# First attention: key stack in two fp32r products, probability tiles summed on GpSimd, reciprocals through DRAM

## What was changed

The key stack's fp32 product becomes two fp32r products: the 64 key latents are stored as a high and a low part on 128 partitions, the folded weights too, and the bias leaves the product and is added by the two instructions that split the result. The set-up and the preparation stage make these parts. The ones products over every tile of exponentials go: GpSimd adds the four key tiles of each head into one, and one product with ones for each group of four heads follows. The sums are copied once (the row sums stand repeated on 32 partitions), stored to DRAM, fetched as 128x16, inverted, stored and spread over the partitions again by four transfers. The blank-row transfers move from GpSimd's queue to SyncE's.

```diff
-    C.gt = keep.sb("gt", [KKW, HA, P])
+    C.gt_high = keep.sb("gt_high", [P, HA, P], F32R)
+    C.gt_low = keep.sb("gt_low", [KD, HA, P], F32R)
+    C.bias_k = keep.sb("bias_k", [P, HA])
+    C.bias_k_lo = keep.sb("bias_k_lo", [P, HA])
     C.wvo = keep.sb("wvo", [P, DK, D])
     C.bias_o = keep.sb("bias_o", [P, D])
     C.wc = keep.sb("wc", [P, DK, P])
-    C.wkk = keep.sb("wkk", [P, DK, KKW])
+    C.wkk = keep.sb("wkk", [P, DK, P])
     C.bias_c = keep.sb("bias_c", [P, 1])
-    C.bias_kk = keep.sb("bias_kk", [KKW, 1])
+    C.bias_kk = keep.sb("bias_kk", [P, 1])
+    C.lo_kk = keep.sb("lo_kk", [P, 1])
...
             for a, z in blocks:
                 load(C.wc[:, :, a:z], T["W_DQ"].rearrange("(k p) n -> p k n", p=P))
                 load(C.bias_c[a:z, :], column("b_DQ"))
-            load(C.wkk[:, :, 0:DC], T["W_DKV"].rearrange("(k p) n -> p k n", p=P))
-            load(C.wkk[:, :, DC:DC + DR], T["W_KR"].rearrange("(k p) n -> p k n", p=P))
-            load(C.bias_kk[0:DC, :], column("b_DKV"))
-            load(C.bias_kk[DC:DC + DR, :], column("b_KR"))
+            for a in (0, KD):
+                load(C.wkk[:, :, a:a + DC], T["W_DKV"].rearrange("(k p) n -> p k n", p=P))
+                load(C.wkk[:, :, a + DC:a + KD], T["W_KR"].rearrange("(k p) n -> p k n", p=P))
+                load(C.bias_kk[a:a + DC, :], column("b_DKV"))
+                load(C.bias_kk[a + DC:a + KD, :], column("b_KR"))
             eng.wait_ge(loaded, loads)
...
-            eng.memset(C.gt[KKW - 1:KKW, :, ROW_M:ROW_M + 2], 1.0)
+            eng.memset(gt[KD:KKW, :, ROW_M:ROW_M + 2], 1.0).then_inc(one_row, 1)
+            eng.tensor_copy(C.gt_high[0:KD, :, :], gt[0:KD, :, :]).then_inc(one_row, 1)
+            eng.wait_ge(one_row, 4)
+            eng.tensor_copy(C.gt_high[KD:P, :, :], C.gt_high[0:KD, :, :].bitcast(F32))
+            eng.tensor_tensor(C.gt_low[:], gt[0:KD, :, :], C.gt_high[0:KD, :, :].bitcast(F32), ALU.subtract)
+            eng.wait_ge(bias_psum, 1)
+            eng.tensor_copy(C.bias_k[:], pqr[:, 0, 0:HA]).then_inc(one_row, 1)
+            eng.wait_ge(one_row, 5)
+            eng.tensor_scalar(C.bias_k_lo[:], C.bias_k[:], C.lo_k[:, 0:1], None, ALU.mult)
...
+            eng.wait_ge(one_row, 3)
+            for h in range(HA):
+                ins = eng.matmul(pqr[:, 0, h:h + 1], gt[:, h, :], C.ident[0:KKW, KD:KKW], start=True, stop=True)
+            ins.then_inc(bias_psum, 1)
...
-                    eng.wait_ge(kk_ready, x.n + 1)
-                    eng.tensor_scalar(L.kk[:, x.n, :], kk[:], 1.0, None, ALU.mult)
+                    eng.wait_ge(kk_high, x.n + 1)
+                    eng.scalar_tensor_tensor(L.kk[:, x.n, :], khi[:].bitcast(F32), C.lo_kk[:, 0:1], kk[:], ALU.mult, ALU.add)
...
-                    eng.tensor_scalar(L.vt[:, x.n, :, 0:DC], p_vt[:, :, 0:DC], 1.0, None, ALU.mult).then_inc(kept, 1)
+                    eng.tensor_scalar(L.vt[:, x.n, :, :], p_vt[:, :, 0:DC], 1.0, None, ALU.mult).then_inc(kept, 1)
...
                 eng.activation(kk[:], p_kk[:], ACT.Identity, bias=C.bias_kk[:, 0:1]).then_inc(kk_ready, 1)
+                eng.wait_ge(kk_ready, b + 1)
+                eng.activation(khi[:], kk[:], ACT.Copy).then_inc(kk_high, 1)
...
-    SHIFT, WEIGH, COPY, NORM = 5, 6, 6, 10
+    SHIFT, WEIGH = 5, 6
+    ONES, COPY, SUMS, FETCH, INVERT, SPREAD, NORM = 9, 9, 10, 11, 12, 13, 15
...
-        @block.gpsimd
-        def _(eng):
-            blank_rows(eng, blank, blank_ready)
-            eng.dma_start(T["xs"][TOKENS:TOKENS + CAP, :].rearrange("(i p) d -> p i d", p=P), blank[:, :, 0:D]).then_inc(blank_stored, 16)
-            with eng.Fori(0, E) as e:
-                wait_apart(eng, C, exp_done, e * (NA // E) * QT)
-                eng.dma_start(T["xe"].rearrange("(e i p) d -> e p i d", i=CT, p=P)[e], blank[:]).then_inc(blank_stored, 16)
-            eng.wait_ge(blank_stored, 16 * (E + 1))
...
+        @block.gpsimd
+        def _(eng):
+            blank_rows(eng, blank, blank_ready)
+
+            def add(x, t, h):
+                eng.wait_ge(exp_done, four(x) * 16 + (t * FOUR + h + 1))
+                if t == 1:
+                    if h == 0:
+                        wait(eng, ones_done, four(x))
+                    left = pt[0][:, h, :]
+                else:
+                    eng.wait_ge(added_done, four(x) * 12 + ((t - 2) * FOUR + h + 1))
+                    left = added[:, h, :]
+                eng.tensor_tensor(added[:, h, :], left, pt[t % 2][:, h, :], ALU.add).then_inc(added_done, 1)
+
+            def slot(u, item):
+                to_add, t = stepped(item, u, SHIFT)
+                if to_add and t:
+                    for h in range(FOUR):
+                        add(to_add, t, h)
+
+            pipeline(eng, NA, R, NORM, slot)
+
         @block.sync
         def _(eng):
-            def loads(turn):
-                for p in range(R):
-                    c, h = p // HA, p % HA
-                    b = turn * 2 + c
-                    if h == 0:
-                        wait_apart(eng, C, k_psum, b * HA - HA)
-                        eng.dma_start(kk[c][:], L.kk[:, b, :]).then_inc(kk_loaded[c], 16)
-                        wait_apart(eng, C, s_psum, (b * HA - HA) * QT)
-                        eng.dma_start(cmb[c][:].bitcast(F32), L.cm[:, b, :].bitcast(F32)).then_inc(cmb_loaded[c], 16)
-                    if h == 2:
-                        wait_apart(eng, C, ones_done, b * HA - HA)
-                        eng.dma_start(vt[c][:], L.vt[:, b, :, :]).then_inc(vt_loaded[c], 16)
-                    wait_apart(eng, C, t_psum, (turn * (R // FOUR) + p // FOUR) * 16 - 19 + h % FOUR)
-                    eng.dma_start(cm[p % RB][0:ROW_KB, :].bitcast(F32), L.cm[0:ROW_KB, b, :].bitcast(F32)).then_inc(cm_loaded[p % RB], 16)
-
-            loads(0)
-            with eng.Fori(1, B // 2) as turn:
-                loads(turn)
+            eng.wait_ge(blank_ready, 2)
+            eng.dma_start(T["xs"][TOKENS:TOKENS + CAP, :].rearrange("(i p) d -> p i d", p=P), blank[:, :, 0:D]).then_inc(blank_stored, 16)
+
+            def loads(x):
+                c, h, b = x.p // HA, x.p % HA, x.turn * 2 + x.p // HA
+                if h == 0:
+                    wait_apart(eng, C, k_psum, b * HA - HA)
+                    eng.dma_start(kk[c][:].bitcast(F32), L.kk[:, b, :].bitcast(F32)).then_inc(kk_loaded[c], 16)
+                    wait_apart(eng, C, s_psum, (b * HA - HA) * QT)
+                    eng.dma_start(cmb[c][:].bitcast(F32), L.cm[:, b, :].bitcast(F32)).then_inc(cmb_loaded[c], 16)
+                if h == 2:
+                    wait_apart(eng, C, values_done, b * HA - HA)
+                    eng.dma_start(vt[c][:], L.vt[:, b, :, :]).then_inc(vt_loaded[c], 16)
+                wait_apart(eng, C, t_psum, four(x) * 16 - 19 + h % FOUR)
+                eng.dma_start(cm[x.p % RB][0:ROW_KB, :].bitcast(F32), L.cm[0:ROW_KB, b, :].bitcast(F32)).then_inc(cm_loaded[x.p % RB], 16)
+
+            def fetched(x):
+                wait_apart(eng, C, sums_ready, four(x) + 1)
+                eng.dma_start(T["sums"][four(x)], sums[0:P:DC, :]).then_inc(sums_stored, 16)
+                wait_apart(eng, C, sums_stored, four(x) * 16 + 16)
+                wait_apart(eng, C, rec_done, four(x))
+                wait_apart(eng, C, recs_stored, four(x) * 16)
+                eng.dma_start(rec[:], T["sums"].rearrange("f h (r c) -> f (h r) c", r=DC)[four(x)]).then_inc(sums_fetched, 16)
+
+            def spread_over(x):
+                wait_apart(eng, C, rec_done, four(x) + 1)
+                eng.dma_start(T["recs"].rearrange("f h (r c) -> f (h r) c", r=DC)[four(x)], rec[:]).then_inc(recs_stored, 16)
+                wait_apart(eng, C, recs_stored, four(x) * 16 + 16)
+                wait_apart(eng, C, u_done, four(x))
+                for h in range(FOUR):
+                    eng.dma_start(spread[h * DC:(h + 1) * DC, :], T["recs"][four(x), h:h + 1, :].to_broadcast([DC, S])).then_inc(recs_spread, 16)
+
+            def slot(u, item):
+                if x := item(0):
+                    loads(x)
+                    if x.p % 2 == 0:
+                        eng.dma_start(T["xe"].rearrange("(e i p) d -> e p i d", i=CT, p=P)[x.turn * (R // 2) + x.p // 2], blank[:]).then_inc(blank_stored, 16)
+                if (x := item(FETCH)) and u % FOUR == FETCH % FOUR:
+                    fetched(x)
+                if (x := item(SPREAD)) and u % FOUR == SPREAD % FOUR:
+                    spread_over(x)
+
+            pipeline(eng, NA, R, NORM, slot)
...
-                eng.matmul(p_k[:], C.gt[:, x.p % HA, :], kk[c][:], start=True, stop=True).then_inc(k_psum, 1)
+                eng.matmul(p_k[:], C.gt_high[:, x.p % HA, :], kk[c][:], start=True, stop=False)
+                eng.matmul(p_k[:], C.gt_low[:, x.p % HA, :], kk[c][0:KD, :], start=False, stop=True).then_inc(k_psum, 1)
...
-            def weighted(x, t, out, columns, copied, done):
+            def weighted(x, t):
                 if t == 0:
```

(159 more changed lines are left out.)

## The computation

```python
c_q = h_t @ W_DQ + b_DQ
c_kv = h_t @ W_DKV + b_DKV
q_c = (c_q @ W_UQ + b_UQ) ...; k_c = (c_kv @ W_UK + b_UK) ...; v_c = (c_kv @ W_UV + b_UV) ...
q_r = (c_q @ W_QR + b_QR) ...; k_r = (h_t @ W_KR + b_KR)[:, None, :, :]     # shared by the 8 heads
scores = einsum('bhsd,bhtd->bhst', concat([q_c, q_r]), concat([k_c, k_r])) / sqrt(160)
o = einsum('bhst,bhtd->bhsd', softmax(scores), v_c)
x = x + o.transpose(0, 2, 1, 3).reshape(b, s, 1024) @ W_O + b_O             # b=8, s=512, 8 heads
```

## Where the time went without the edit

| | us |
|---|---|
| time, median of 3 runs | 2820.56 (2815.92 to 2823.27) |
| the profiled execution: time | 2818.6 |
| the profiled execution: span of the trace | 2817.0 |
| TensorE busy, whole span | 2400.0 (85%) |
| VectorE busy, whole span | 1662.7 (59%) |
| ScalarE busy, whole span | 1340.5 (48%) |
| GpSimd busy, whole span | 1284.9 (46%) |
| mean granted TensorE clock | 0.935 |

### One profiled run, no edit

How to read it: one execution, slowest core, us unless ns; L and a number is a source line. 1 busy time by engine, 2 the same in 40 slices (tenths; PEclk the granted TensorE clock), 3 DMA queues, 4 the chain that set the end, 5 groups by cost and what they waited for, 6 DMA issues and landing times. The chain is left out here.

```text
span 2817.0 us, 49907 instructions
## 1 busy us (share of the span) xinstructions
PE 2400.0 (85%) x15468; PEld 1782.0 (63%) x15468; DVE 1662.7 (59%) x3647; ACT 1340.5 (48%) x3215; POOL 1284.9 (46%) x1358
## 2 busy tenths in 40 slices
PE   4799999676399999669999999999978984999993
PEld 2343333454299999646666666666656764999993
DVE  3678887688355555346656665666537773555551
ACT  1367776111155555435665665656611112565551
POOL 0100000256557888723333333333404553878885
PEclk8789999788699999879999999999989996999996
DMA  3123332133468777721111111111134534787775
GB/s 92 58 91 122 108 119 88 65 128 114 148 144 184 162 178 164 142 82 48 52 55 46 51 51 56 49 47 51 58 110 143 164 125 149 163 180 163 169 172 101
DMA packets 214969, 309.17 MB, mean 110 GB/s; under 512 B 19644, under 2 KB 170111, under 8 KB 214680
## 3 DMA queue, kind: packets, MB, share of 16 engines
q1 hardware_dynamic: 144872, 177.44, 20.2%
q0 software_dynamic: 69808, 127.64, 19.6%
q10 hardware_dynamic: 128, 2.10, 0.2%
HBM read 133.84 MB, written 157.19 MB: 103 GB/s over the span
## 5 line engine op out<-in xcount | busy, mean ns | idle before, releaser
L1507 POOL TENSOR_SCALAR hb_pr<-hb_pr,hb_rec 128x128 f32<-128x128 f32 (+3 forms) x512 | 262.4, 529 | 426.2 <-DVE hb_rec L1699 426.2
L1650 ACT ACTIVATE hb_pr<-hb_p_s,hb_nmax 128x128 f32<-128x128 f32 (+3 forms) x512 | 265.0, 524 | 221.5 <-DVE hb_nmax L1695 221.5
L1355 POOL DMA_INDIRECT token_rows<-ea_y,ea_token x160 | 260.7, 1629 | 90.1 <-issue 50.8
L1355 POOL DMA_INDIRECT token_rows<-eb_y,eb_token x160 | 261.4, 1633 | 87.7 <-issue 48.1
L1695 DVE TENSOR_REDUCE hb_nmax<-hb_p_s 128x2 f32<-128x256 f32 (+3 forms) x256 | 204.4, 820 | 12.0 <-issue 5.2
L1586 PE MATMUL hb_p_t<-k_ident,hb_pr 128*128 128x128 f32 x1280 | 179.2, 279 | 29.0 <-POOL hb_pr L1507 20.5
L758 DVE TENSOR_REDUCE ha_nmax<-ha_p_s 128x1 f32<-128x512 f32 x256 | 174.9, 690 | 47.3 <-PE ha_p_s L620 40.7
L696 ACT ACTIVATE ha_pt<-ha_p_t 128x512 f32<-128x512 f32 x256 | 146.4, 598 | 85.7 <-PE ha_p_t L636 83.7
L1586 PEld LDWEIGHTS hb_p_t<-k_ident,hb_pr 128*128 128x128 f32 x1280 | 141.1, 141 | 70.5 <-issue 31.2
L565 POOL DMA_DIRECT2D expert_in<-ha_blank x32 | 28.1, 877 | 332.8 <-ACT ha_pt L696 322.3
L945 POOL DMA_INDIRECT expert_in<-mb_h,mb_index x128 | 126.9, 992 | 78.5 <-DVE mb_index L866 40.0
(11 more groups left out here) (391 smaller groups left out, 6736.5 us busy)
## 6 DMA issues: line engine op xcount, KB each, us to landing
ea_w<-in_L_ffn_w SPq DMA_DIRECT2D x96, 256.0 KB
eb_w<-in_L_ffn_w SPq DMA_DIRECT2D x96, 256.0 KB
expert_in<-ha_blank POOLq DMA_DIRECT2D x32, 722.5 KB, 4.5
ea_xin<-expert_in SPq DMA_DIRECT2D x32, 722.5 KB
expert_in<-hb_blank POOLq DMA_DIRECT2D x32, 722.5 KB, 4.5
eb_xin<-expert_in SPq DMA_DIRECT2D x32, 722.5 KB
heads_b_out<-hb_o SPq DMA_DIRECT2D x64, 256.0 KB, 2.0
mb_oT<-heads_b_out SPq DMA_DIRECT2D x8, 2048.0 KB, 13.2
```

Source lines behind the costliest of these rows:

```text
L1355: eng.indirect_dma_start(T["xs"], bass.IndirectOffsetOnAxis(ap=token[x.p][:, i:i + 1], axis=0), y[x.p % 2][:, i, :], None, bounds_check=TO ...
L1507: ins = eng.tensor_scalar(pr[x.p % 2][:, h, part], pr[x.p % 2][:, h, part], rec[:, t, h:h + 1], 1.0, ALU.mult, ALU.mult)
L1650: ins = eng.activation(pr[x.p % 2][:, h, part], p_s[t % 2][:, h, 0:(t + 1) * P], ACT.Exp, bias=nmax[:, t, h:h + 1], accum_out=sums[:, t, h ...
```

## Timing with the edit

The kernel now needs 4.2% more time.

The changed kernel takes 2936.72 us (median; 2930.78 to 2942.83) against 2819.31 us before: ratio 1.0416, 95% interval 1.039 to 1.0442. It is slower by 117 us; the profiled execution has a span of 2935.8 us.

The account below looks back on a forecast made before the run. TensorE set the pace before; afterwards a ring through GpSimd's additions would, at 4.65 us a slot. Saving 43 us in the loop less 19 given back makes 24 us faster: 2795 us, between 2767 and 2825.

Parts of the forecast that it names:

- counted VectorE as relieved: Head loop of the first attention: VectorE loses the 0.94 us reciprocal and needs about 3.8 of its 4.7 us a slot.
- The step that took 1.284 us for an addition: GpSimd in the head loop: each 128x512 addition takes 1.284 us, twelve per four slots, so 15.4 us.
- a ring of twelve additions and three microseconds: Head loop: additions, 15.4 us, plus ones, key and score products and an exponential, 3 us: 18.4 us per four slots, 4.6 each.
- The rival that the prediction priced: GpSimd's additions take 1.6 us, the ring 22 us per four slots, 5.5 a slot: 2849 us; slower overall had chance 0.16.
- The step "0.4 us saved": TensorE, each slot: the key product falls from 1.02 us to about 0.6 as two pipelined fp32r products, saving 0.4.
- The step "0.8 us saved": TensorE, each slot: the ones products, 1.06 us, come once in four slots instead of every slot, saving 0.8 us.
- each engine's sum (ScalarE 4.0 us, VectorE 3.8): Head loop, work per slot after the change: TensorE about 4.2 us, VectorE about 3.8, ScalarE 4.0; none alone stays the limit.
- not 43: Head loop: 0.7 us saved in each of 62 slots that count, 43 us in all.
- The estimate was 19 us: Given back outside the loop's saving: set-up about 8 us, preparation about 4, last four heads' reciprocals about 7; together 19.
- 12 expected: Before the loop: set-up splitting the stacked weights and loading more columns, about 8 us, and an activation per batch, about 4.
- 7 expected: End of the loop: the last four heads' reciprocals go through four transfers in a row, about 7 us.

## Review

### Why the prediction was wrong

The forecast was 24 us faster, 2795 us; the kernel became 117 us slower, 2936.7 us.

**The main cause, which no step of the prediction had.** GpSimd's additions hold VectorE. Two VectorE instructions on 128x4 elements, a cast and a subtraction, turn each head's maxima into the rows that TensorE multiplies. They took 0.17 us each before and up to 1.28 and 1.20 us after, ending where a running addition ended in the slots looked at (0.17 us each still in a slot where GpSimd stood idle), and TensorE's wait for them rose from 1.7 to 54.5 us in a loop that became 84 us longer; the rest of the 84 was not split up. Additions on unrelated data that no other engine waited for cost 81.7 us (2838.2 to 2919.9 us) in a kernel without any others. With the two small instructions removed (the low part of the maxima left out) the changed kernel took 2856.7 us, 80 us less; the same edit in the kernel before gave 7 us. With TensorE's work that of the changed kernel and no additions at all (the sums of three of the four key tiles left out), the time was 2823.0 us: the additions and the waits they bring cost 113.7 us, and what else the change gained and gave back nearly cancelled (2820.9 us before). The prediction counted VectorE as relieved, since it lost a 0.94 us reciprocal, and looked for a collision only in GpSimd's own time.

The Trainium skill, on the page "SBUF — State Buffer", section "Who interferes with whom", says that a VectorE instruction with two SBUF inputs contends with a GpSimd instruction that reads SBUF, that copies and casts can too, when their operands allow a mode that uses two ports, and that the one that comes second "fully blocks". The trace agrees: the subtraction, both of whose inputs lie in SBUF, has a median of 1.18 us instead of 0.17, the cast goes up to 1.28 us, while the maxima, which read PSUM, keep their 0.69 us, and the instruction that finishes the key stack, with one tile in PSUM and one in SBUF, its 0.74.

**The additions' own size and the ring.** The step that took 1.284 us for an addition was right (1.275 and 1.307 us measured). The step that made a ring of twelve additions and three microseconds the pace, 4.6 us a slot, was not what set it: the slot was 6.71 us, and GpSimd waited 222 us for exponentials. The rival that the prediction priced, additions of 1.6 us, did not happen; it would have given 5.5 us a slot, for another reason than the one that held.

**The key product.** The step "0.4 us saved" failed. The prediction took 1.02 us before and 0.6 after. A single fp32r product shows 0.40 us, but two of them behind each other held TensorE for 0.75 us; and the 1.02 us before was the length of two records that run on beside the next product, which started 0.45 us after the first of them. The key product with the shifted product behind it took 1.09 us after and 1.08 us before. With this part and the transfers but no additions, and the ones products in every slot, the slot was 5.34 us, before 5.35.

**The ones products.** The step "0.8 us saved" was right for TensorE's work and wrong for the slot. With only that work gone and no additions, the slot fell by 0.29 us, from 5.34 to 5.05, since TensorE then waited for the exponentials. The prediction looked at each engine's sum (ScalarE 4.0 us, VectorE 3.8) and put the next limit at the ring of additions, 4.6 us; the chain of shifted products and exponentials through two tiles, which it did not price, stood at 5.05. So even without the hold, 24 us could not come: in that run the loop was 18.6 us shorter than before, not 43, the later start and the longer end took 16.6 us back, and the kernel stood at 2823.0 us, as before (ratio 1.0012).

**What was given back.** The estimate was 19 us, and without the additions it was about right: with the ones products back in every slot the kernel took 19.6 us more than before (2838.2 against 2818.6), the loop starting 15.4 us later (12 expected) and the end 6.3 us longer (7 expected). In the changed kernel the start moved by 15.0 us and the end by 17.9: besides the transfers, 9.0 us, the sums of the last four heads wait for eight additions in a row, 10.3 us.

**The clock**, 1.00 or 2.4 GHz throughout from 200 to 440 us before, fell there to means of 0.74 to 0.80, stretches at 2.4 and at 1.2 GHz mixed (eight products with the values take 1.06 us in one and 1.94 in the other), while TensorE waited up to 1.8 us at a time. It is not the main cause: with additions on unrelated data it was 0.89 to 0.97 and the slot 6.62 us instead of 6.71.

**What stays open.** With the two small instructions removed from the changed kernel the time was 2856.7 us, 34 us above the kernel with the same TensorE work and no additions; in the profiled executions 28 of 32 us lie ahead of the first load behind the loop. In it the 128x512 normalisation on VectorE was still held, 1.8 us instead of 0.69 in most groups. How much of the 34 us is that, and how much the waits on the additions, was not tried; of the rest, in stages that no edit touches, the cause is not known.

### What to carry to other kernels

Before work is moved to GpSimd, list the short VectorE instructions that stand between two other engines and see where their inputs lie: here a subtraction with both inputs in SBUF and a cast inside SBUF each lasted up to about as long as the GpSimd instruction beside it, and the engine whose next instruction needed them paid for it. A dummy load on the idle engine, with nobody waiting for it, prices that in one run. And an engine that is busy all the time tells where the limit is, not how far the next one stands behind; take the work out once before building the replacement.

### What the runs showed of the hardware

- A VectorE instruction of 0.17 us lasts up to 1.28 us beside GpSimd additions of 128x512, while the additions take 1.25 to 1.28 us at the least and in the median (1.80 at most), whether or not another engine waits for their sums.
- The hold can outlast one addition: beside eight additions in a row a 128x512 VectorE product of two SBUF tiles, 0.69 us alone, took 5.02 us and ended 0.55 us behind the last of them. With additions that nobody waited for, the longest such product took 6.18 us.
- The activation that splits the key stack takes 0.77 us with a scale and a bias for each partition, where the plain copy took 0.59.
